# A graph network on 8 cores: V and U in two float32r halves instead of three bf16 parts

**Trace summary.** How to read it: one execution, slowest core, us unless ns; L and a number is a source line. 1 busy time by engine, 2 the same in 40 slices (tenths; PEclk the granted TensorE clock), 3 DMA queues, 4 the chain that set the end, 5 groups by cost and what they waited for, 6 DMA issues and landing times.

```text
span 115.8 us, 4040 instructions; the slowest of 8 cores (112.3 to 115.8 us)
## 1 busy us (share of the span) xinstructions
PE 97.6 (84%) x1547; PEld 89.7 (78%) x1547; DVE 79.6 (69%) x293; ACT 50.3 (43%) x121; POOL 68.5 (59%) x90
## 2 busy tenths in 40 slices
PE   6749673999688999999999999989899997988700
PEld 6548342998677999998999979979899997977500
DVE  0223496198969999999937989758538838476950
ACT  4002123239036654673365458473554544646120
POOL 0008504845922977689169682998795459366372
PEclk9999999999999999999999999999999999999985
DMA  2799434010111011100101111112211101111011
GB/s 80 119 233 291 151 75 121 23 34 8 32 39 29 6 43 31 37 0 23 34 17 36 34 29 40 31 32 60 53 34 31 36 15 39 39 26 51 3 54 48
DMA packets 14501, 6.13 MB, mean 53 GB/s; under 512 B 11146, under 2 KB 13838, under 8 KB 14478
## 3 DMA queue, kind: packets, MB, share of 16 engines
q1 hardware_dynamic: 14222, 5.31, 18.9%
q0 software_dynamic: 256, 0.52, 1.5%
HBM read 3.05 MB, written 0.52 MB: 31 GB/s over the span
## 4 chain that ended last, share of the span: by engine, by line
PE 40%; POOL 15%; issue 12%; DVE 11%; DMA 9%; SPq 6%; ACT 3%; POOLq 1%; DVEq 0%
PE Z L578 13%; POOL mlo L814 7%; SPq L359 5%; DMA ustack<-parts 5%; PE PU L522 4%; DMA x_in<-in_x_dram 4%; POOL out_dram L843 4%; DVE take L925 4%; PE PS L554 3%; DVE mrest L954 3%; PE Z L583 3%; PE PS L540 3%; POOL parts L808 2%; PE Z L581 2%; POOL base L831 2%
## 5 line engine op out<-in xcount | busy, mean ns | idle before, releaser
L578 PE MATMUL Z<-parts,take 128*128 128x128 bf16 x528 | 49.5, 220 | 3.3 <-issue 1.7
L578 PEld LDWEIGHTS Z<-parts,take 128*128 128x128 bf16 x528 | 39.2, 103 | 5.0 <-issue 4.2
L814 POOL TENSOR_TENSOR mlo<-mrest 128x512 bf16<-128x512 f32 x31 | 32.1, 1040 | 15.8 <-DVE mrest L954 15.6
L695 ACT ACTIVATE m<-Z 128x512 f32<-128x512 f32 (+1 forms) x48 | 26.8, 560 | 28.7 <-PE Z L583 23.7
L583 PE MATMUL Z<-ustack,CB 99*128 99x128 bf16 x165 | 36.4, 220 | 0.0
L954 DVE SCALAR_TENSOR_TENSOR mrest<-Z,m 128x512 f32<-128x512 f32 x32 | 21.9, 683 | 5.4 <-ACT m L695 5.3
L808 POOL TENSOR_TENSOR parts<-uvrest,parts 128x256 bf16<-128x256 f32 x16 | 10.8, 680 | 15.7 <-ACT parts L681 15.7
L925 DVE TENSOR_TENSOR take<-rank,CB 128x112 bf16<-128x112 bf16 (+9 forms) x88 | 19.1, 282 | 0.1
L540 PE MATMUL PS<-W,m 128*128 128x20 f32 (+1 forms) x96 | 16.4, 249 | 0.0
L583 PEld LDWEIGHTS Z<-ustack,CB 99*128 99x128 bf16 x165 | 15.9, 96 | 0.0
L540 PEld LDWEIGHTS PS<-W,m 128*128 128x128 f32 x96 | 14.7, 191 | 0.5
(11 more groups left out here) (94 smaller groups left out, 158.5 us busy)
## 6 DMA issues: line engine op xcount, KB each, us to landing
ustack<-parts SPq DMA_DIRECT2D x90, 24.0 KB, 1.9
CB<-in_tables_bf_dram SPq DMA_DIRECT2D x3, 352.0 KB, 5.8
adj_in<-in_adj_turned_dram SPq DMA_DIRECT2D x2, 128.0 KB, 3.9
x_in<-in_x_dram SPq DMA_DIRECT2D x2, 128.0 KB, 5.3
w1T<-in_w_turned_dram SPq DMA_DIRECT2D x1, 256.0 KB, 5.7
adj_in<-in_adj_turned_dram SPq DMA_DIRECT2D x1, 256.0 KB, 3.2
x_in<-in_x_dram SPq DMA_DIRECT2D x1, 256.0 KB, 4.9
CF<-in_tables_f_dram SPq DMA_DIRECT2D x1, 187.0 KB, 5.4
```

The costliest lines, as they stand in the source:

```text
L578: mm(o, take[:, g, 128 * t:128 * t + 128], parts[:, s, p, D:2 * D], start=(p == 0), stop=False)
L695: nc.scalar.activation(m[:, k % 2, tiles, :], Z[q][:, 0:tiles.stop - tiles.start, :], ACT.Relu).then_inc(m_ok[q], 1)
L814: P.tensor_tensor(mlo[:, k % 2, tiles, :], rest, top(rest), ALU.subtract).then_inc(mlo_ok[q], 1)
```

**Old kernel.**

| | before |
|---|---|
| time, median of 2 (lowest, highest) | 116.89 us (116.85, 116.93) |
| profiled execution, span of the slowest core | 115.8 us (cores 112.3 to 115.8) |
| granted TensorE clock, mean of core 0 | 0.984 |
| PE busy | 97.6 us (84%), 1547 matmul records |
| PE weight loads busy | 89.7 us (78%) |
| VectorE busy | 79.6 us (69%) |
| ScalarE busy | 50.3 us (43%) |
| GpSimd busy | 68.5 us (59%) |
| DMA packets, and those under 512 B | 14501, 11146 |
| stack transfers | 90, of 24.0 KB, 1.9 us from issue to landing |

**Reference program.**

```python
def gnn(h, adj_mask, w1, b1, w2, b2):          # h (64, 128, 128) f32, two layers
    for l in range(2):
        wi, wj = w1[l][:, :d], w1[l][:, d:]
        ai = einsum('bnd,od->bno', h, wi)      # U
        aj = einsum('bnd,od->bno', h, wj)      # V
        m = relu(ai[:, :, None, :] + aj[:, None, :, :] + b1[l])
        m = einsum('bijd,od->bijo', m, w2[l]) + b2[l]
        m = m * adj_mask[..., None]            # some 6% of adj_mask is not zero
        h = h + m.sum(axis=2)
    return h

out = layernorm(x + gnn(x, adj, w1, b1, w2, b2))
```

**Change tried.** U and V are kept as two float32r halves each. `take`, `every` and `pick` are float32r. There is one stack a quad, with rows 0 to 125 for the two halves of the quad's rows of U and rows 126 and 127 for b1. A tile is three matmuls: one on the stack, two on V. ScalarE writes the high half, VectorE the low one; the steps for the middle and the low part are gone. GpSimd clears the stack, and turns the two bf16 tables into float32r ones before its other work. To fit, some tiles share memory (`y` is `adj_in`, `outs` is `x_in`). The tables of places are kept, `REST_AT` under the name `HALF_AT`.

```diff
-BLOCKS = [0, 16, 32, 48, 80, 96]
...
+QUAD_ROWS = [(WINDOWS[4 * q][0], WINDOWS[min(4 * q + 4, TILES) - 1][1]) for q in range(QUADS)]
+BIAS_ROW = 126
...
-    pick[96:99] = 1
+    pick[BIAS_ROW:BIAS_ROW + 2] = 1
     for t in range(TILES):
         for e in range(128):
-            r = ROWS[128 * t + e] - BLOCKS[BLOCK_OF[t]]
-            pick[3 * r:3 * r + 3, t, e] = 1
+            r = ROWS[128 * t + e] - QUAD_ROWS[t // 4][0]
+            pick[2 * r:2 * r + 2, t, e] = 1
...
+    f32, bf16, u16, half = mybir.dt.float32, mybir.dt.bfloat16, mybir.dt.uint16, mybir.dt.float32r
...
-        pick, every = [CB[:, SMALL_B + i * SLOTS:SMALL_B + (i + 1) * SLOTS].rearrange("p (n e) -> p n e", e=128) for i in (2, 1)]
+        picks = sb("picks", [128, 2, SLOTS])
+        every, pick = [picks[:, i, :].rearrange("p (n e) -> p n e", e=128) for i in range(2)]
...
-        take = sb("take", [128, GRAPHS, SLOTS], bf16)
+        take = sb("take", [128, GRAPHS, SLOTS])
...
-        uvrest = sb("uvrest", [128, 2, 2 * D])
-        parts = sb("parts", [128, LAYERS * HOLD, 3, 2 * D], bf16)
-        ustack = sb("ustack", [128, LAYERS * HOLD, len(BLOCKS), D], bf16)
+        parts = sb("parts", [128, LAYERS * HOLD, 2, 2 * D])
+        ustack = sb("ustack", [128, LAYERS * HOLD, QUADS, D])
...
-        y = sb("y", [128, GRAPHS, D])
+        y, outs = adj_in, x_in
...
             def stack(k):
...
-                sp.wait_ge(uvmid_ok, k + 1)
...
-                for n, r in enumerate(BLOCKS):
-                    sp.dma_start(ustack[0:96, s, n, :], parts[r:r + 32, s, :, 0:D]).then_inc(stacked[s][BLOCK_QUAD[n]], 16)
+                for q, (lo, hi) in enumerate(QUAD_ROWS):
+                    sp.dma_start(ustack[0:2 * (hi - lo), s, q, :], parts[lo:hi, s, :, 0:D]).then_inc(stacked[s][q], 16)
...
             def value_step(g):
...
-                    last = mm(o, take[:, g, 128 * t:128 * t + 128], top(adjw[:, g, :, lo:hi]), start=True, stop=True)
+                    last = mm(o, top(take[:, g, 128 * t:128 * t + 128]), top(adjw[:, g, :, lo:hi]), start=True, stop=True)
...
             def z_unit(n, before=None):
...
-                    for p in range(3):
-                        mm(o, take[:, g, 128 * t:128 * t + 128], parts[:, s, p, D:2 * D], start=(p == 0), stop=False)
                     if k < UNSTACKED:
-                        for p in range(3):
-                            last = mm(o, every[:, t, :], parts[:, s, p, 0:D], start=False, stop=(p == 2))
+                        for p in range(2):
+                            mm(o, every[:, t, :].bitcast(half), parts[:, s, p, 0:D].bitcast(half), start=(p == 0), stop=False)
                     else:
-                        last = mm(o, pick[0:99, t, :], ustack[0:99, s, BLOCK_OF[t], :], start=False, stop=True)
+                        mm(o, pick[:, t, :].bitcast(half), ustack[:, s, q, :].bitcast(half), start=True, stop=False)
+                    for p in range(2):
+                        last = mm(o, take[:, g, 128 * t:128 * t + 128].bitcast(half), parts[:, s, p, D:2 * D].bitcast(half),
+                                  start=False, stop=(p == 1))
...
             def uvhi_step(k):
...
-                copy(parts[:, s, 0, :], PU[:, 0:2 * D]).then_inc(uvhi_ok, 1)
-
-            def uvmid_step(k):
-                act.wait_ge(uvrest_ok, k + 1)
-                copy(parts[:, buffer_of(k), 1, :], uvrest[:, k % 2, :]).then_inc(uvmid_ok, 1)
+                copy(parts[:, s, 0, :].bitcast(half), PU[:, 0:2 * D]).then_inc(uvhi_ok, 1)
...
         def _(pool):
...
+            def table_step(i, loaded, done):
+
+                pool.wait_ge(loaded, 16)
+                P.tensor_copy(picks[:, i, :].bitcast(half), CB[:, SMALL_B + (i + 1) * SLOTS:SMALL_B + (i + 2) * SLOTS])\
+                    .then_inc(done, 1)
...
-            def uvlo_step(k):
-                pool.wait_ge(uvmid_ok, k + 1)
-                s = buffer_of(k)
-                P.tensor_tensor(parts[:, s, 2, :], uvrest[:, k % 2, :], parts[:, s, 1, :], ALU.subtract).then_inc(uvlo_ok, 1)
...
+            P.memset(ustack[:, :, :, :], 0.0).then_inc(clear_ok, 1)
+            table_step(0, every_in, every_ok)
+            pool.wait_ge(every_ok, 1)
             b1_step()
+            pool.wait_ge(b1_ok, 4)
+            table_step(1, pick_in, pick_ok)
             for n in range(BEFORE, UNITS):
                 unit(n)
...
             def take_step(g, i):
...
-                    o = take[:, g, off:off + rows * cap].rearrange("p (s k i) -> p s k i", k=cap, i=strip)
+                    o = take[:, g, off:off + rows * cap].bitcast(half).rearrange("p (s k i) -> p s k i", k=cap, i=strip)
...
-            def uvrest_step(k):
+            def uvlo_step(k):
                 dve.wait_ge(uvhi_ok, k + 1)
-
-                if k >= 2:
-                    dve.wait_ge(uvlo_ok, k - 1)
-                V.tensor_tensor(uvrest[:, k % 2, :], PU[:, 0:2 * D], parts[:, buffer_of(k), 0, :], ALU.subtract)\
-                    .then_inc(uvrest_ok, 1)
+                both = parts[:, buffer_of(k), :, :]
+                V.tensor_tensor(both[:, 1, :].bitcast(half), PU[:, 0:2 * D], both[:, 0, :], ALU.subtract).then_inc(uvlo_ok, 1)
```

More of the change, by code:

```diff
@@ L81 @@
 assert QUADS == 3 and SPLIT_W <= 512 and WHOLE_W <= 128
-BLOCKS = [0, 16, 32, 48, 80, 96]
-BLOCK_OF = [next(n for n, r in enumerate(BLOCKS) if r <= lo and hi <= r + 32) for lo, hi in WINDOWS]
-BLOCK_QUAD = [min(t // 4 for t in range(TILES) if BLOCK_OF[t] == n) for n in range(len(BLOCKS))]
-QUAD_BLOCKS = [16 * BLOCK_QUAD.count(q) for q in range(QUADS)]
+QUAD_ROWS = [(WINDOWS[4 * q][0], WINDOWS[min(4 * q + 4, TILES) - 1][1]) for q in range(QUADS)]
+BIAS_ROW = 126
+assert all(2 * (hi - lo) <= BIAS_ROW for lo, hi in QUAD_ROWS)
 BEFORE = -8
 UV_AT = [-6, -4, 1, 2, 6, 8, 12, 15, 16, 20, 23, 26, 29, 31, 34, 39]
-REST_AT = [-6, -4, 1, 2, 6, 8, 12, 15, 17, 20, 24, 25, 29, 31, 36, 39]
-MID_AT = [-3, -1, 1, 3, 6, 8, 14, 17, 19, 22, 25, 26, 30, 32, 36, 39]
+HALF_AT = [-6, -4, 1, 2, 6, 8, 12, 15, 17, 20, 24, 25, 29, 31, 36, 39]
 LO_AT = [-7, -3, 2, 2, 6, 8, 14, 15, 16, 22, 23, 25, 30, 30, 38, 38]
@@ L191, in gnn_kernel @@
 def gnn_kernel(nc, x, adj, b1, b2, adj_turned, w1_turned, w2_turned, cf, cb, out):
-    f32, bf16, u16 = mybir.dt.float32, mybir.dt.bfloat16, mybir.dt.uint16
+    f32, bf16, u16, half = mybir.dt.float32, mybir.dt.bfloat16, mybir.dt.uint16, mybir.dt.float32r
     ALU, ACT, AX = mybir.AluOpType, mybir.ActivationFunctionType, mybir.AxisListType
@@ L222, in gnn_kernel @@
         b1col = sb("b1col", [128, LAYERS])
-        b1rest = sb("b1rest", [128, 2, LAYERS, D])
-        b1own = sb("b1own", [128, 3, LAYERS, D], bf16)
-        b1mix = sb("b1mix", [128, 2, LAYERS, D], bf16)
+        b1half = sb("b1half", [128, 2, LAYERS, D])
+        b1own = sb("b1own", [128, 2, LAYERS, D])
+        b1mix = sb("b1mix", [128, LAYERS, D])
         adj_in = sb("adj_in", [128, GRAPHS, NODES])
         x_in = sb("x_in", [128, GRAPHS, D])
-        junk = sb("junk", [128, 3, GRAPHS, 128], bf16)
+        junk = sb("junk", [128, 2, GRAPHS, 128], bf16)
         place = sb("place", [128, GRAPHS])
@@ L260, in gnn_kernel @@
         quarter, root, inv, refined, rstd, shift = [sb(n, [128, GRAPHS]) for n in "quarter root inv refined rstd shift".split()]
-        outs = sb("outs", [128, GRAPHS, D])
         Z = [ctx.enter_context(nc.psum_tensor(f"Z{i}", [128, 4, D], f32)) for i in range(QUADS)]
@@ L286, in gnn_kernel @@
         uv_done, z_done, sum_done, count_done = [sem(f"pe_{s}") for s in "uv z sum count".split()]
-        uvhi_ok, uvmid_ok, root_ok, table_ok = [sem(f"act_{s}") for s in "uvhi uvmid root table".split()]
+        uvhi_ok, root_ok, table_ok = [sem(f"act_{s}") for s in "uvhi root table".split()]
         m_ok = [sem(f"act_m{q}") for q in range(QUADS)]
-        (nzT_ok, perm_ok, nz_ok, take_ok, uvrest_ok, ones_ok, warm_ok, last_mlo_ok, sT_ok,
+        (nzT_ok, perm_ok, nz_ok, take_ok, uvlo_ok, ones_ok, warm_ok, last_mlo_ok, sT_ok,
          norm_ok, quarter_ok, shift_ok, outs_ok, overs_ok, some_ok,
          flag_ok) = [sem(f"dve_{s}") for s in (
-            "nzT perm nz take uvrest ones warm last_mlo sT norm quarter shift outs overs some flag".split())]
+            "nzT perm nz take uvlo ones warm last_mlo sT norm quarter shift outs overs some flag".split())]
         mrest_ok = [sem(f"dve_mrest{q}") for q in range(SPLIT_QUADS)]
         mlo_ok = [sem(f"pool_mlo{q}") for q in range(SPLIT_QUADS)]
[L295 to L300, removed]
+        b1_ok, hsum_ok, adjw_ok, base_ok, every_ok, pick_ok, clear_ok = [sem(f"pool_{s}") for s in (
+            "b1 hsum adjw base every pick clear".split())]
+        adjg, pairs = [m[:, i, 0:STEP, :] for i in range(2)]
+        ug, vg, baseg, rowsumg, xTg, hTg = [m[:, i, STEP + n, :] for i in range(2) for n in range(3)]
+        sTg = sb("sTg", [128, 128])
         overs = sb("overs", [128, 1])
@@ L373, in _ @@
             sp.dma_start(b1row[0:1, :, :], b1_rows).then_inc(b1_loaded, 16)
```

(63 more changed lines are left out.)

**After the run.** Change in run time: +51.2%.

| | before | after |
|---|---|---|
| time, median of 2 (lowest, highest) | 116.89 us (116.85, 116.93) | 177.21 us (176.76, 177.66) |
| ratio, 95% interval | | 1.512 (1.499 to 1.524) |
| span of the slowest core, profiled execution | 115.8 us | 175.6 us |
| PE busy | 97.6 us (84%) | 155.9 us (89%) |
| VectorE busy | 79.6 us | 90.3 us |

A forecast was written before the change was run, and what follows sets the result against it. The prediction took TensorE to set the pace between 26 and 106 us, with VectorE limiting further gain. Its sum was 116.9 - 5.4 (tiles of Z) - 2 (waits) + 0.5 (GpSimd) = 110 us, range 103 to 124.

The forecast's parts named there:

- What bounds the kernel: Between 26 and 106 us TensorE sets the pace, busy 19.79 and 19.34 of 20.00 us; tile cost decides the change's worth.
- The price of float32r: Matmuls of Z: one pass, load mostly hidden, 65 ns each, 195 ns a tile, minus 5.4 us over 165 tiles.
- its own bound of 285 ns a tile: Tiles of Z: at 95 ns a float32r matmul a tile takes 285 ns and the change costs 9.4 us.
- The clock: TensorE between 26 and 106 us: full granted clock in the two stretches shown; no term for a change of it.
- The strongest way to the other side: Tiles of Z: float32r paid in four passes, 0.63 us a tile, plus 66 us, 181 us; slower by over 2% 0.36.
- The gain beside it: U and V steps leave ScalarE and GpSimd, six stack transfers a turn become three; 2 us for all such waits.
- GpSimd's new steps: Ahead of GpSimd's first work: clearing the stack and two table copies, estimated at 0.5 us on the path.
- the 9.4 us counted at the bf16 price: Tiles of Z: three float32r matmuls at the bf16 price take 171 ns a tile, and 165 tiles save 9.4 us.

**Why the prediction was wrong.**

Forecast were 110 us, in a range of 103 to 124, with a chance of 0.36 for slower; measured were 177.21 us against 116.89.

**Main cause.** The three float32r matmuls of a tile. With them alone turned into bf16, the kernel took 121.14 us: they are 56 of the 60 us. They cost in two ways, and the second is the larger.

- *Price.* A float32r matmul with 128 stationary columns takes some 112 ns at full clock where a bf16 one takes 57. In a program of nothing but rows of matmuls its price was nearly the same for 128 and for 256 moving columns, and half as much with 64 stationary ones, which is what it costs if the load of the four-byte stationary operand takes two cycles a column and the moving columns stream behind it. Three of them are 0.33 us a tile, four bf16 ones were 0.23. At full clock that is 165 times 0.106 us, an estimate of 17.5 us more than before.
- *Clock.* PE waited for VectorE ahead of the first tile, the clock fell to 1.2 GHz, and the work that followed did not bring it back for long: core 0 stood at 0.50 from 16 to 120 us, with PE busy for 20.00 of the 20 us from 60 on, and a tile took 0.64 us. Core 1 had its clock back near 52 us and ended at 145.2 us; core 0 had it back at 120 and ended at 175.6. So 68 us more at half clock cost 30 us, or 0.45 us each. At that rate the 98 us from core 0's first tile to 120 us cost some 44 us, an estimate; it leaves some 12 of the 56 us for the price. Against bf16 the price is 539 matmuls times 55 ns, 30 us of PE's time, but in the kernel with bf16 matmuls PE waits for VectorE (17.59 of 20 us busy) and spends some time at half clock too, so that not all of it shows. The two shares are not measured apart. Before the change the clock fell as well (three bf16 matmuls took 0.32 us at 20 us), and bf16 work had them at 0.18 us by 24 us.

That both go with the loads is borne out by the kernel with the two halves of V side by side in one float32r matmul of 256 columns: the same columns, one load less a tile, 0.23 us a tile, 129.76 us. On its slowest core the clock was back at 32 us and, after 7 us more at half, from 43 to 80 us. What in these loads keeps the clock low stays open.

**What bounds the kernel.** That TensorE sets the pace between 26 and 106 us was right as long as its work isn't made smaller. The step from there, that what a tile costs is what the change is worth, held upwards only.

**The price of float32r: the first step that failed.** It was taken as 65 ns, "one pass with the load mostly hidden", minus 5.4 us. It is 112 ns: one pass is right, but the load isn't hidden, it hides the stream. In the prediction's sum that is plus 17.5 us in place of minus 5.4, and with the rest of the sum unchanged 133 us, above the range. The rows of before had the hint: a float32 pair cost 0.19 us for 20 moving columns, and that is the load and little else. The prediction read 95 ns from it, called that the upper bound, and then chose a value below. At its own bound of 285 ns a tile it had plus 9.4 us.

**The clock: the second, and the larger.** The prediction took full clock as given, since the windows between 40 and 80 us showed it, and so put nothing for it where the estimate above has 44 us. That the clock depends on what kind of matmul follows a wait was not in it.

**The strongest way to the other side** was given as 181 us by four passes of 128 columns, 0.63 us a tile. That the number came close is luck, as the mechanism did not hold: at full clock a tile takes 0.33 us, and 256 columns cost 121 ns where 128 cost 112. The 0.64 us on core 0 are the price of one load a matmul at half clock.

**The gain beside it.** The middle and low steps of U and V did go, stack transfers fell from 90 to 45, and GpSimd from 68.5 to 63.5 us. The 2 us for that were not measured apart.

**GpSimd's new steps** were put at 0.5 us on the path, and this term was too small. They run beside the writing of `take`, and instructions of VectorE and GpSimd that start together end nearly together there (1.36 and 1.39 us): the first 19 instructions on `take` lasted 8.28 us in place of 2.71, and 7.99 us on core 0 with `take` in bf16 again, so that most of it isn't the width. PE waited 4.04 us for `take` ahead of its first tile in place of 1.72, and the tile started at 22.2 us instead of 19.8. Left out of the prediction was also that a four-byte `take` is dearer to write: 278 ns an instruction in place of 215 by the medians. With bf16 matmuls its width is worth five points of the ratio (1.040 with the wide `take`, 0.990 with the bf16 one). And the 9.4 us counted at the bf16 price were not there to be had: with three bf16 matmuls a tile and bf16 `take` the kernel took 116.13 us, 1% under the one before, since PE, busy for 18.4 of 20 us, then waits for others. Which of the waits takes the rest was not tried, nor was the kernel without GpSimd's table steps.

**What to carry to other kernels.**

A float32r matmul is paid by the load of its stationary columns as much as by its moving ones: with 128 against 128, three float32r matmuls were dearer than four bf16 ones, while 256 moving columns came for hardly more than 128. Ask of each new matmul not only what it costs at full clock but also whether it brings the clock back after a wait; the spread between cores that run the same program shows it. When the busiest engine is relieved, look first at the second one, here VectorE at 17.6 of 20 us, at what the new type costs it to write, and at what GpSimd does beside it.

**What the runs showed of the hardware that was not expected.**

- Float32r of 128 moving columns kept a full clock for 16.75 us without a gap, and did not bring back a half one in 32 us of unbroken work, on any of eight cores, in a program of nothing but rows of matmuls. In the kernel, where bf16 and float32 sums stand between, core 0 took some 100 us for it. With 64 bf16 matmuls put ahead of the first tile, a wait of 1.45 us among such work was followed on one core by half clock from 24 to 116 us.
- Float32r of 64 moving columns lost a full clock within 2.8 to 4.0 us on seven of eight cores with PE never idle. Float32r of 128 moving columns with 64 stationary ones brought it back on six of them.
- On core 7 the granted clock stood at 1.00 while 146 instructions ran in 20 us, as on core 0 at 0.50. Pace and record have to be read together.
- 256 moving columns of float32r cost 121 ns, 128 cost 112.
- The equality of two bf16 tiles takes VectorE 278 ns by the median when written as float32r and 215 as bf16. Beside GpSimd's work single instructions of it lasted up to 1.48 us, as long as what GpSimd ran at that time.
